# Mamba layer and LoRA expert FFN on one core: last sequence's states divided anew, z's silu ahead of x's, FFN pieces at other tiles

## The edit

In the last sequence ScalarE scales twelve states and VectorE adds four; the accumulating DMAs go from six to eleven places there, the last of which is left to TensorE's flips, as before. In every sequence the first input product of x stands one unit later, and z's silu stands ahead of x's. Constants, normalisation and preparation pieces of the FFN's first group stand at other units of the last sequence. Counts of semaphores follow from sums over sequences.

```diff
 SHARED = ((0, 1, 6, 7, 9, 12, 14), ...)
-TURNS = len(SHARED[0])
+LAST_SHARED = ((0, 1, 3, 5, 7, 8, 9, 10, 11, 12, 13, 14),) * DC
 DIRECT = 1
-SUM_AT = (6, 9, 11, 12, 14, 16)
+SUM_AT, LAST_SUM_AT = (6, 9, 11, 12, 14, 16), (3, 5, 7, 9, 10, 11, 12, 13, 14, 15, 16)
+def shared_of(m):
+    return LAST_SHARED if m == SEQS - 1 else SHARED
+def sum_at(m):
+    return LAST_SUM_AT if m == SEQS - 1 else SUM_AT
...
-    X_IN, Z_IN = ((10, 13, 16, 20), (49, 52, 56, 58))
+    X_IN, Z_IN = ((11, 13, 16, 20), (49, 52, 56, 58))
...
         def add_parts(m, n):
-            for k, turn in enumerate(LATER):
-                if SUM_AT[k] == n and (m < SEQS - 1 or k < SUMS - 1):
-                    pool.wait_ge(part_ready, PS * m + turn_done(max(turn, DIRECT)))
-                    if begun(SUMS * m + k):
-                        pool.wait_ge(part_added, 16 * (SUMS * m + k))
+            for k, turn in enumerate(later(m)):
+                at = sums_through(m - 1) + k
+                if sum_at(m)[k] == n and (m < SEQS - 1 or k < len(later(m)) - 1):
+                    pool.wait_ge(part_ready, parts_through(m - 1) + turn_done(m, max(turn, DIRECT)))
+                    if at > 0:
+                        pool.wait_ge(part_added, 16 * at)
                     pass_waits(pool, pool_passed)
-                    nc.gpsimd.dma_start(part_sum[:, :, :], part[:, (SUMS * m + k) % 2], accum_op=ALU.add).then_inc(part_added, 16)
+                    nc.gpsimd.dma_start(part_sum[:, :, :], part[:, at % 2], accum_op=ALU.add).then_inc(part_added, 16)
...
             if q == SILU:
+                if begun(s):
+                    gate_silu(s - 1, 1 - par)
                 act.wait_ge(conv_step, (TAPS - 1) * DC * (s + 1))
                 nc.scalar.activation(xc[:, par], xc[:, par], ACT.Silu).then_inc(xc_ready, 1)
-                if begun(s):
-                    gate_silu(s - 1, 1 - par)
                 nc.scalar.preload_act_table_set("natural_log_exp_and_others")
...
         def scaled(m, par, n, i):
-            turn = SHARED[i].index(n)
+            turn = shared_of(m)[i].index(n)
...
-                k = LATER.index(turn)
-                to = part[:, (SUMS * m + k) % 2, i]
-                if begun(SUMS * m + k - 1):
-                    act.wait_ge(part_added, 16 * (SUMS * m + k - 1))
+                before = sums_through(m - 1) + later(m).index(turn) - 1
+                to = part[:, (before + 1) % 2, i]
+                if before > 0:
+                    act.wait_ge(part_added, 16 * before)
...
-    CONSTANTS, CONSTANTS_OUT, SPLIT_EARLY = 15, 29, (28,)
-    NORMALISE = (24, 25, 26, 27)
-    NORM_EARLY, PREP_EARLY = ((18, 21, 99), (101, 102, 103)), (28, 30, 32, 34, 36, 38, 43, 45, 49, 51, 53, 55, 57, 59, 61, 63)
+    CONSTANTS, CONSTANTS_OUT, SPLIT_EARLY = 17, 33, (36,)
+    NORMALISE = (22, 26, 27, 28)
+    NORM_EARLY, PREP_EARLY = ((13, 16, 99), (101, 102, 103)), (29, 31, 33, 35, 38, 40, 44, 46, 50, 52, 54, 56, 57, 59, 61, 63)
```

More of the change, by code:

```diff
@@ L32, with turns, later, adds_through @@
 SHARED = ((0, 1, 6, 7, 9, 12, 14), (0, 1, 6, 7, 9, 12, 14), (0, 1, 6, 7, 9, 12, 14), (0, 1, 6, 7, 9, 12, 14))
-TURNS = len(SHARED[0])
+LAST_SHARED = ((0, 1, 3, 5, 7, 8, 9, 10, 11, 12, 13, 14),) * DC
 DIRECT = 1
-LATER = tuple(k for k in range(TURNS) if k != DIRECT)
-SUM_AT = (6, 9, 11, 12, 14, 16)
+SUM_AT, LAST_SUM_AT = (6, 9, 11, 12, 14, 16), (3, 5, 7, 9, 10, 11, 12, 13, 14, 15, 16)
 LAG = 1
-YS, PS, SUMS = DC * (NS - TURNS), DC * TURNS, len(LATER)
 LORA_SCALE = 2.0
[L42 to L59, removed]
+def shared_of(m):
+    return LAST_SHARED if m == SEQS - 1 else SHARED
+def turns(m):
+    return len(shared_of(m)[0])
+def later(m):
+    return tuple(k for k in range(turns(m)) if k != DIRECT)
+def sum_at(m):
+    return LAST_SUM_AT if m == SEQS - 1 else SUM_AT
+def adds_through(m):
+    return DC * sum(NS - turns(j) for j in range(m + 1))
+def parts_through(m):
+    return DC * sum(turns(j) for j in range(m + 1))
+def sums_through(m):
+    return sum(len(later(j)) for j in range(m + 1))
+def shared(m, n, i):
+    return n in shared_of(m)[i]
+def on_act(m, n, i):
+    return sum(shared(m, *divmod(t, DC)) for t in range(DC * n + i))
+def on_dve(m, n, i):
+    return DC * n + i - on_act(m, n, i)
+def turn_done(m, k):
+    return max(on_act(m, shared_of(m)[i][k], i) for i in range(DC)) + 1
 def begun(count):
@@ L261, in taken @@
     def taken(m, n, i):
-        if shared(n, i):
-            return part_ready, PS * m + on_act(n, i) + 1
-        return y_done, YS * m + on_dve(n, i) + 1
+        if shared(m, n, i):
+            return part_ready, parts_through(m - 1) + on_act(m, n, i) + 1
+        return y_done, adds_through(m - 1) + on_dve(m, n, i) + 1
     def x_bank(c):
@@ L473, in prep @@
                 if begun(UNITS * (s - 1)):
-                    act.wait_ge(y_done, YS * (s - 1))
-                    act.wait_ge(part_ready, PS * (s - 1))
+                    act.wait_ge(y_done, adds_through(s - 2))
+                    act.wait_ge(part_ready, parts_through(s - 2))
                     act.wait_ge(v_ready, UNITS * (s - 1))
@@ L510, in tail @@
                 k = O_COPY.index(q)
-                act.wait_ge(y_done, YS * (s + 1))
+                act.wait_ge(y_done, adds_through(s))
                 if begun(s):
@@ L563, in main @@
                         ms, t = behind(m, DC * n + i)
-                        if shared(t // DC, t % DC):
+                        if shared(ms, t // DC, t % DC):
                             scaled(ms, par if DC * n + i >= DC + LAG else 1 - par, t // DC, t % DC)
@@ L640, in scalar @@
         for t in range(UNITS - DC - LAG, UNITS):
-            if shared(t // DC, t % DC):
+            if shared(SEQS - 1, t // DC, t % DC):
                 scaled(SEQS - 1, 1, t // DC, t % DC)
@@ L680, in tail @@
                 dve.wait_ge(o_ready, 2 * s + j // 2 + 1)
-                dve.wait_ge(y_done, YS * (s + 1))
+                dve.wait_ge(y_done, adds_through(s))
                 nc.vector.bn_stats(stats2[:, j], o[:, j]).then_inc(st2_done, 1)
@@ L693, in add @@
             dve.wait_ge(ht_done, at + 1)
-            before = [k for k in range(n) if not shared(k, i)]
+            before = [k for k in range(n) if not shared(m, k, i)]
             if not before:
@@ L699, in add @@
             else:
-                dve.wait_ge(y_done, YS * m + on_dve(before[-1], i) + 1)
+                dve.wait_ge(y_done, adds_through(m - 1) + on_dve(m, before[-1], i) + 1)
                 nc.vector.scalar_tensor_tensor(y_acc[:, i], ht_ps[i % 2], scale, y_acc[:, i],
@@ L718, in main @@
                         ms, t = behind(m, DC * n + i)
-                        if not shared(t // DC, t % DC):
+                        if not shared(ms, t // DC, t % DC):
                             add(ms, par if DC * n + i >= DC + LAG else 1 - par, t // DC, t % DC)
@@ L782, in vector @@
         for t in range(UNITS - DC - LAG, UNITS):
-            if not shared(t // DC, t % DC):
+            if not shared(SEQS - 1, t // DC, t % DC):
                 add(SEQS - 1, 1, t // DC, t % DC)
@@ L879, in tail @@
                 c = ACC_FLIP.index(q)
-                pe.wait_ge(y_done, YS * (s + 1))
+                pe.wait_ge(y_done, adds_through(s))
                 last = s == SEQS - 1
-                pe.wait_ge(part_added, 16 * (SUMS * (s + 1) - last))
-                pe.wait_ge(part_ready, PS * (s + 1))
+                pe.wait_ge(part_added, 16 * (sums_through(s) - last))
+                pe.wait_ge(part_ready, parts_through(s))
                 if c < 2:
@@ L889, in tail @@
                     pe.wait_ge(y1_done, DC * s + c - 1)
-                accs = [y_acc, part_sum] + ([part[:, (SUMS * SEQS - 1) % 2]] if last else [])
+                accs = [y_acc, part_sum] + ([part[:, (sums_through(SEQS - 1) - 1) % 2]] if last else [])
                 for k, acc in enumerate(accs):
@@ L1469, in silu_of @@
             if at == 0:
-                act.wait_ge(mamba["part_added"], 16 * (SUMS * SEQS - 1))
+                act.wait_ge(mamba["part_added"], 16 * (sums_through(SEQS - 1) - 1))
                 act.wait_ge(mamba["acc_tp"], DC * SEQS)
@@ L1699, in product @@
             else:
-                dve.wait_ge(mamba["part_added"], 16 * (SUMS * SEQS - 1))
+                dve.wait_ge(mamba["part_added"], 16 * (sums_through(SEQS - 1) - 1))
                 dve.wait_ge(mamba["acc_tp"], DC * SEQS)
```

## The program it belongs to

```python
# x: (16, 512, 256) float32
def layer(x):                      # first half: a selective scan
    x, z = split(layernorm(x) @ W_in.T)          # 512 channels each
    x = silu(conv1d(x, taps=4) + conv_b)
    dt, B, C = split(x @ W_x.T)                  # 64, 16, 16
    delta = softplus(dt @ W_dt.T + b_dt)
    h[n][t] = exp(delta[t] * A[n]) * h[n][t-1] + delta[t] * B[t, n] * x[t]   # 16 states n
    y = sum_n h[n] * C[:, n] + Dp * x
    return (y * silu(z)) @ W_out.T
x = x + layernorm(layer(x))
# second half: FFN of 1024, 8 experts of rank-16 LoRA, the top two of each token
x = x + layernorm(ffn(layernorm(x)))
```

## The kernel as it stood

| | |
|---|---|
| median of 3 runs | 3057.08 us (3055.82 to 3057.71) |
| the profiled execution: its own time | 3058.17 us |
| its span in the trace | 3056.1 us |
| first and last scan start | 45.1 and 1757.2 us |
| busy over the span: TensorE, VectorE, ScalarE, GpSimd | 92%, 85%, 66%, 63% |
| granted TensorE clock, mean | 0.993 |

### Profiler output for the unedited kernel

One profiled execution on the slowest core, in us unless ns is written; L12 is line 12 of the kernel. 1 busy time (PEld: TensorE's weight loads), 2 busy tenths in 40 slices (PEclk: granted clock), 3 DMA queues, 4 the chain that ended last, 5 costly groups with the idle time before them and its releaser, 6 DMA issues.

```text
span 3056.1 us, 51029 instructions
## 1 busy us (share of the span) xinstructions
PE 2826.9 (92%) x16776; PEld 2258.5 (74%) x16776; DVE 2590.1 (85%) x3648; ACT 2015.9 (66%) x3298; POOL 1932.7 (63%) x2049
## 2 busy tenths in 40 slices
PE   8898898889889888988988799999999999999997
PEld 5677677667766776776777678888888888888886
DVE  7999999999999999999999977777777777777764
ACT  7887888788788888878886644444444444444443
POOL 3778877878877787888778444444444444444444
PEclk9999999999999999999999899999999999999998
DMA  1423433343343334234324320000000000000000
GB/s 47 83 61 72 90 65 68 77 84 69 70 91 65 68 77 84 68 72 91 67 58 94 71 83 15 22 22 21 21 21 22 21 21 22 21 21 22 15 15 21
DMA packets 67151, 160.28 MB, mean 52 GB/s; under 512 B 4112, under 2 KB 53520, under 8 KB 54224
## 3 DMA queue, kind: packets, MB, share of 16 engines
q0 software_dynamic: 13680, 99.62, 16.5%
q1 hardware_dynamic: 53216, 57.41, 5.8%
HBM read 40.62 MB, written 16.78 MB: 19 GB/s over the span
## 4 chain that ended last, share of the span: by engine, by line
PE 38%; DVE 8%; issue 2%; ACT 2%; POOL 1%; DMA 0%; DVEq 0%; POOLq 0%; ACTq 0%
PE bx_ps L1751 19%; PE ht_ps L1751 5%; PE side L1755 5%; PE bx_ps L1755 5%; DVE h L715 1%; PE ht_ps L808 1%; DVE f_rw L1590 1%; PE bx_ps L808 1%; DVE f_a_parts L1709 1%; DVE y_acc L701 1%; DVE f_a L1703 1%; PE side L803 1%; ACT f_a_parts L1479 1%; DVE f_select L1601 1%; DVE f_top_sum L1586 1%
## 5 line engine op out<-in xcount | busy, mean ns | idle before, releaser
L715 DVE TENSOR_TENSOR_SCAN h<-da,bx_ps 128x512 f32<-128x512 f32 x1024 | 1218.2, 1206 | 73.8 <-PE ht_ps L808 34.7
L383 POOL TENSOR_SCALAR v<-u_t,bc 128x512 f32<-128x512 f32 x1024 | 715.9, 803 | 130.2 <-PE bx_ps L808 90.3
L808 PE MATMUL ht_ps<-ident,h 128*128 128x128 f32 x4096 | 631.9, 277 | 148.7 <-DVE y_acc L701 100.0
L1361 POOL TENSOR_TENSOR f_aw<-f_a,f_rw_all 128x512 f32<-128x512 f32 x256 | 336.0, 1313 | 669.3 <-DVE f_a L1703 388.9
L532 ACT ACTIVATE da<-delta,a_neg 128x512 f32<-128x512 f32 x1024 | 700.1, 719 | 5.2 <-DVE h L715 5.1
L808 PEld LDWEIGHTS bx_ps<-ident,v 128*128 128x128 f32 x4096 | 491.7, 142 | 239.0 <-issue 171.6
L808 PE MATMUL bx_ps<-ident,v 128*128 128x128 f32 x4096 | 623.4, 275 | 24.3 <-POOL v L383 24.3
L808 PEld LDWEIGHTS ht_ps<-ident,h 128*128 128x128 f32 x4096 | 462.5, 142 | 214.1 <-DVE h L715 153.6
L1709 DVE TENSOR_TENSOR f_a_parts<-f_a,f_a_parts 128x512 fp32r<-128x512 f32 x256 | 246.2, 962 | 221.0 <-ACT f_a_parts L1479 220.9
L701 DVE SCALAR_TENSOR_TENSOR y_acc<-ht_ps,bc,y_acc 128x512 f32<-128x512 f32 x512 | 370.8, 725 | 0.9 <-PE ht_ps L808 0.9
L550 ACT ACTIVATE part<-ht_ps,bc 128x512 f32<-128x512 f32 x384 | 263.1, 685 | 118.2 <-PE ht_ps L808 116.8
(11 more groups left out here) (218 smaller groups left out, 4518.9 us busy)
## 6 DMA issues: line engine op xcount, KB each, us to landing
part_sum<-part POOLq DMA_DIRECT2D x95, 1024.0 KB, 7.3
xs<-in_x SPq DMA_DIRECT2D x16, 512.0 KB, 8.2
xr<-in_x SPq DMA_DIRECT2D x16, 512.0 KB, 3.8
x_between<-xr SPq DMA_DIRECT2D x16, 512.0 KB, 2.9
f_xg<-x_between SPq DMA_DIRECT2D x16, 512.0 KB, 3.9
f_xr<-x_between SPq DMA_DIRECT2D x16, 512.0 KB, 4.9
out<-f_o SPq DMA_DIRECT2D x16, 512.0 KB, 2.9
w_in<-in_w_in SPq DMA_DIRECT2D x1, 1024.0 KB, 6.1
```

Of the source, the lines that this page charges most:

```text
L383: nc.gpsimd.tensor_scalar(v[:, n % 2, j], u_t[:, par, j], bc[:, par, j, n:n + 1], 1.0, ALU.mult, ALU.mult).then_inc(v_ready, 1)
L715: nc.vector.tensor_tensor_scan(h[:, n % 2, i], da[:, n % 2, i], bx_ps[i][:, :], 0.0, ALU.mult, ALU.add).then_inc(scan_done, 1)
L808: last = nc.tensor.transpose(out[:, i * P:(i + 1) * P], b, ident[:, :])
L1361: nc.gpsimd.tensor_tensor(aw[:, k], a[:, k], rw_all[par][:, k], ALU.mult).then_inc(aw_step, 1)
```

## Measured

New time over old: 0.9868, so faster.

The changed kernel takes 3017.58 us (median of 4 runs, 3011.65 to 3019.34) against 3056.99 us before: ratio 0.9868, 95% interval 0.9851 to 0.9885, 39.4 us less. The profiled execution took 3017.84 us, its span is 3016.1 us.

What follows compares the result with a forecast made beforehand. VectorE was taken to set the pace through the sequences, busy 102.31 of 106.90 us. 3057 - 9 (steady sequences) - 6 (last sequence) = 3042 us, likeliest 3043 us, 8 times in 10 within 3032 to 3055 us.

Steps and rivals of the forecast that it cites:

- 9 us in the steady sequences: Every steady sequence: z's silu ahead of x's returns 0.6 us net, over 15 sequences 9 us; the moved input product nothing.
- 6 us in the last one: Last sequence: twenty adds leaving VectorE, at most 14.5 us, credited with 6 us, less than half.
- The moved input product, put at nothing: Steady sequences: moving the input product was put at nothing, with no reason given.
- The silu exchange, put at 0.6 us a pass: ScalarE's silu block shortens by about 1.6 us; most of VectorE's 1.1 us of waits behind it return, 0.6 us net.
- the deduction for x's later silu: Steady sequences: x's silu ends slightly later, so of 1.1 us of VectorE waits only 0.6 us net was expected.
- the brakes: Last sequence: ScalarE already busy 17.25 of 20 us between 1690 and 1710 us; accumulating transfers wait in a row, 7.3 us each.
- the 6.7 us of a state that the prediction used: Last sequence: a state lasts 106.90/16 = 6.7 us or less, while states 7 to 14 need one transfer each.
- the losing side: Sums stretched to 10 us take 70 us against 68, last landing adds 8 us, silu exchange nothing: 3067 us; slower 0.13.

## Looking back

### Why the prediction was wrong

The prediction said 3043 us, 14 us less, by two terms: 9 us in the steady sequences, 6 us in the last one. Measured were 39.4 us less, outside its range. The side was right and both sizes were wrong.

**The main cause.** ScalarE and TensorE run their fixed programs in order, and two pieces stood at places where they held up VectorE, which sets the pace. Putting the first input product of x one unit later took 20.2 us off by itself, putting z's silu ahead of x's took 20.8 us, both together 40.3 us. All of the gain lies there, in 15 passes of 2.7 us less each on average (an undisturbed one goes from 106.2 to 103.3 us).

**The moved input product, put at nothing: this is the step that failed most.** The first input product of x went from unit 10 to unit 11, and the prediction gave no reason for the zero. VectorE's waits in one pass were read in one place, behind the silu block; those of 0.64, 0.85 and 0.37 us around units 10 to 13, larger in sum, were not priced. TensorE had flipped four sums beside its normal flips, in time with VectorE's four extra operations; at unit 10 VectorE's extra work ends, but the product gave TensorE more. And ScalarE took up the product's four consumers before a scaling that a bank was waiting for. One unit later the consumers stand behind that scaling and 1.86 us of waits became 0.40.

**The silu exchange, put at 0.6 us a pass.** The mechanism was right: z's silu fills a wait of 1.56 us for the convolution, and the block without decays shortens from 7.87 to 6.32 us. Both waits behind it, 0.59 and 0.53 us, went in full, and the deduction for x's later silu was not called for. 20.8 us over 15 passes are 1.4 us, somewhat more than the 1.12 us of waits. Part of that may be that each wait also costs an overlap: a scan of 1.21 us lets its successor start 1.13 us after it when nothing waits, an estimated 0.16 us for two waits. The rest is not explained.

The Trainium skill, "PSUM — Partial Sum Buffer", section "Engine vs sequencer instructions", calls the queues of ScalarE, VectorE and GpSimd "strict FIFO". The trace agrees: a decay whose inputs were long there began only behind both silus and the table load.

**The last sequence, put at 6 us: nothing measurable.** With those two moves alone and the last sequence untouched the kernel took 3014.96 us, and the whole change 3017.58 us. Giving VectorE its nine states back there made 3011.76 us. The step that failed is the credit of 6 us for the adds taken off VectorE; the prediction saw the brakes and still credited nearly half:

- The accumulating transfers did go one at a time. From the sum of state 7 to that of state 13 six steps took 1662.9 to 1709.9 us, 7.8 us each, against the 6.7 us of a state that the prediction used. The profile names a transfer as what GpSimd waited for at two of these seven issues, and as what ScalarE waited for before three scalings (2.9 us); that the chain also caused VectorE's waits is not shown.
- VectorE, spared twenty adds (at most 14.5 us), was busy 96.58 us where with the old division and the new units of the FFN pieces it is busy 103.48 us, and its scans ended no sooner from the sequence's start (104.9 against 104.6 us). The scans waited 7.2 us instead of 0.2, and four of the FFN's small operations, each beside GpSimd's `v`, took 5.4 us longer.
- With the FFN pieces at their old units the new division did bring the scans' end forward, to 105.5 us from 108.7 us, and the kernel was no faster for it (3018.09 against 3014.96 us, intervals overlapping). From the start of the last sequence (VectorE's first `y1` in it) to the end of the span it took 1406.9 us there and 1406.6 us in the changed kernel. Four traces with the old division and the old units took 1402.4 to 1406.4 us, and the one with the old division and the new units 1401.7 us. So the new division gave no gain over that stretch; that it costs a few us is possible and not shown.
- The final landing was priced only on the losing side. The last transfer took 12.8 us beside the weight loads of the FFN, the first of which was issued 0.3 us after it, against 6.9 us before, where it was issued 13.5 us ahead of them. TensorE stood 5.6 us before the flips of the sums; with that transfer left out it stood 1.0 us, and the kernel took 3009.58 us.

What the FFN pieces are worth with either division stays open: 3018.09 us with the new division and the old units, 3014.96 us with both old, 3011.76 us with the old division and the new units; the intervals of all three overlap. In the traces the scans of the last sequence end 4.1 us sooner with the new units when the division is the old one (104.6 against 108.7 us), and only 0.6 us sooner when it is the new one (104.9 against 105.5 us). So either part alone brings the scans forward, and together they bring little more. The old division with the new units had the lowest time of the kernels that compute the whole result, 3011.76 us, and a direct timing of it against the steady parts alone, with more rounds, was not made.

### What to carry to other kernels

List every wait of the engine that sets the pace over one whole steady pass before pricing a reordering, and multiply by the passes: nine waits of 0.2 to 0.9 us were 4.3 us a pass, of which the two moves took back 2.6 us, 15 times. When a piece moves on another engine, ask what stands behind it in that engine's program, not only what it feeds. Price work given to a chain of serial transfers by the chain's pace (7.8 us a step here), and its last landing beside whatever is loaded at that time. Count what an engine is spared only after looking at how long its other operations take in the new order: here 5.4 us of at most 14.5 us went there.

### What the runs showed of the hardware that was not expected

The accumulating transfer of 1 MB landed in 7.1 us in the median of the changed kernel (7.3 us before, 6.9 to 9.1 us) and in 12.8 us at the end of the last sequence, where the first weight load was issued 0.3 us after it (DMA share 0.99, 269 GB/s in the stretch before it landed). With the FFN pieces at the old units it had a start of 1.5 us on the loads and landed in 8.8 us; in the kernel before it had landed before they began, in 6.9 us.

One of the FFN's splits on VectorE, a subtraction of two tiles of 128x512, takes 0.65 to 0.69 us in six of the traces: the kernel before, the three with only one or both of the two moves, and those with the old division or the old units. In the changed kernel it took 3.17 us, and 3.02 us with the last accumulating transfer left out. Timeline of VectorE and then of GpSimd in the changed kernel:

```profile
1663.89 3.17 DVE L1568 TENSOR_TENSOR f_w_h<-f_raw_w_h,f_w_h 128x512 fp32r<-128x512 f32 x1
```
```profile
1663.53 2.97 POOL L417 TENSOR_SCALAR v<-u_t,bc 128x512 f32<-128x512 f32 x4
```

It begins while GpSimd makes the four `v` and ends 0.56 us after them. The Trainium skill, "SBUF — State Buffer", section "Who interferes with whom", says that a VectorE instruction with two SBUF inputs contends with a GpSimd instruction that reads SBUF. Both slow cases agree with that: in each the subtraction began 0.4 to 0.5 us after the first of four `v` and ended about 0.56 us after the last. Another case is milder. In the kernel before, a subtraction of the same size (`f_x_t`) began 1.36 us after four `v` had, at 1694.70 us, and took 0.72 us, while these `v` took 3.31 us instead of 2.97. No run here moved the one away from the other alone, so it is not shown as the cause. It is 2.5 us of the 5.4 us by which VectorE's small operations lengthened in the last sequence.

A table load of ScalarE took 1.28 us in every pass, and the activation behind it began 1.29 us after the load's start, with no further gap.
